# Turning the adjacency and the activations of a four-layer graph network on VectorE and the DMA queues instead of TensorE

**Trace summary.** How to read it: one execution, slowest core, us unless ns; L and a number is a source line. 1 busy time by engine, 2 the same in 40 slices (tenths; PEclk the granted TensorE clock), 3 DMA queues, 4 the chain that set the end, 5 groups by cost and what they waited for, 6 DMA issues and landing times.

```text
span 2520.3 us, 37993 instructions
## 1 busy us (share of the span) xinstructions
PE 2423.3 (96%) x13948; PEld 1308.2 (52%) x13948; DVE 1247.0 (49%) x2254; ACT 594.2 (24%) x943; POOL 111.1 (4%) x193
## 2 busy tenths in 40 slices
PE   7197999999999999999999999999999999999998
PEld 4043555555555555555555555555555555544443
DVE  3886666664444444444444445555555554433323
ACT  2584222223222212222223222222222222300000
POOL 0110000002000000000001000000000000100000
PEclk9598999999999999999999999999999999999999
DMA  8674555541111111111111011111111111023332
GB/s 301 251 262 136 177 168 170 173 145 63 40 45 44 42 37 44 44 38 38 44 49 45 17 45 45 44 44 37 42 44 44 33 42 57 0 87 121 132 111 95
DMA packets 73917, 214.01 MB, mean 85 GB/s; under 512 B 6810, under 2 KB 40602, under 8 KB 67026
## 3 DMA queue, kind: packets, MB, share of 16 engines
q1 hardware_dynamic: 73150, 208.12, 24.8%
q0 software_dynamic: 720, 5.24, 0.5%
HBM read 170.83 MB, written 42.51 MB: 85 GB/s over the span
## 4 chain that ended last, share of the span: by engine, by line
PE 79%; issue 13%; DVE 4%; DMA 2%; ACT 0%; POOL 0%; SPq 0%; POOLq 0%; DVEq 0%
PE bank L592 36%; PE bank L619 24%; PE bank L571 6%; PE bank L553 6%; PE bank L602 5%; DMA arow<-in_adj 2%; DVE deg L856 2%; PE bank L501 1%; PE bank L539 1%; DMA v<-in_L_gnn_Wk 1%; DVE v L967 0%; DVE xmax L905 0%; PE bank L494 0%; DVE w L896 0%; DVE pT L896 0%
## 5 line engine op out<-in xcount | busy, mean ns | idle before, releaser
L592 PE MATMUL bank<-v,pT 128*128 128x512 f16 x4224 | 966.3, 380 | 3.6 <-DVE v L967 2.1
L592 PEld LDWEIGHTS bank<-v,pT 128*128 128x128 f16 x4224 | 413.7, 98 | 434.0 <-issue 3.3
L619 PE MATMUL bank<-xT,qT 128*128 128x512 f16 (+1 forms) x3168 | 631.1, 354 | 0.5 <-DVE qT L1005 0.5
L619 PEld LDWEIGHTS bank<-xT,qT 128*128 128x128 f16 x3168 | 293.2, 98 | 293.4 <-DVE qT L1005 1.0
L592 PE MATMUL bank<-v,arow 128*128 128x512 f16 x1408 | 304.1, 379 | 0.0
L984 DVE SCALAR_TENSOR_TENSOR pT<-bank,pT 128x512 f16<-128x512 f32 (+1 forms) x264 | 169.5, 642 | 223.8 <-ACT pT L751 223.8
L751 ACT ACTIVATE pT<-bank 128x512 f16<-128x512 f32 (+1 forms) x264 | 148.2, 561 | 555.2 <-PE bank L571 555.2
L553 PE MATMUL bank<-w,xT 128*128 128x512 f16 x1056 | 244.4, 382 | 9.5 <-DVE xT L955 9.0
L571 PE MATMUL bank<-ident,arow 128*128 128x128 f32 x1452 | 224.1, 273 | 11.7 <-DVE pT L984 10.8
L592 PEld LDWEIGHTS bank<-v,arow 128*128 128x128 f16 x1408 | 137.8, 98 | 166.1
L571 PEld LDWEIGHTS bank<-ident,arow 128*128 128x128 f32 x1452 | 180.8, 141 | 80.5 <-DVE pT L984 11.3
(11 more groups left out here) (129 smaller groups left out, 1224.3 us busy)
## 6 DMA issues: line engine op xcount, KB each, us to landing
arow<-in_adj SPq DMA_DIRECT2D x63, 768.0 KB, 4.2
arow<-in_adj SPq DMA_DIRECT2D x63, 586.0 KB, 3.8
arow<-turned_adjacency SPq DMA_DIRECT2D x22, 1408.0 KB, 6.2
arow<-in_adj SPq DMA_DIRECT2D x21, 1354.0 KB, 6.5
turned_adjacency<-pT SPq DMA_DIRECT2D x110, 256.0 KB, 2.5
xrow<-in_x SPq DMA_DIRECT2D x1, 5376.0 KB
out_x<-xrow SPq DMA_DIRECT2D x21, 256.0 KB
split_weights<-pT POOLq DMA_DIRECT2D x3, 1024.0 KB, 4.1
```

The lines of the kernel that those rows point to most:

```text
L592: last = nc.tensor.matmul(out_bank[s][:, :], left, v16[:, k, vh, :], start=(k == 0 and ph + vh == 0), stop=(k == TILES - 1))
L619: last = nc.tensor.matmul(score_bank[c % 3][:, 0:w], qT[:, s, qh, k, :], xT[:, xh, k, 512 * c:512 * c + w], start=(n == 0), stop=(n == 3 * ...
```

**Timings so far.**

- Median of 3 runs: 2519.12 us (2515.39 to 2520.12)
- The profiled execution: 2522.46 us, its span 2520.3 us
- TensorE busy (matmuls): 2423.3 us, 96%
- VectorE busy: 1247.0 us, 49%
- ScalarE busy: 594.2 us, 24%
- Turning matmuls of the row tiles (L571): 1452, 224.1 us
- Exponentials of one tile on ScalarE (L769): 2634 ns, 44 of them
- Bytes moved by DMA: 214.01 MB, mean 85 GB/s

**Reference program.**

```python
deg = jnp.maximum((adj != 0).astype(jnp.float32).sum(-1), 1.0)
# layer 0: dis = (adj.sum(1) + 1e-8) ** -0.5
x = _layernorm(x + ((dis[:, None] * adj * dis[None, :]) @ x) @ W.T + b)
# layer 1
x = _layernorm(x + softmax((x @ W_Q) @ (x @ W_K).T * adj * scale) @ (x @ W_V))
# layer 2: q, k, v = x @ W.T + b
x = _layernorm(x + softmax(q @ k.T * scale + adj + adj) @ v)
# layer 3: dinv = rsqrt(deg)
x = _layernorm(x + relu((dinv * (adj + I) * dinv @ x + x) @ W + b))
```

**Change tried.** TensorE no longer turns anything but the weights and the first x. VectorE turns each 32x32 block of a row tile in place of its strip (`flip`, into `blocks`), and sixteen DMAs within SBUF, each of 32 partitions and 2816 bytes a partition, put the blocks into the strips where they belong (`columns`): eight for the first half of the rows, issued by SP, eight for the second half, issued by ScalarE. High and low parts are then taken from SBUF in halves. `blocks` and `columns` exist once. After layers 0, 1 and 2, x is flipped by VectorE too, stored to memory in four DMAs a tile and fetched turned. x no longer stays in SBUF: GpSimd's queue loads and stores it a tile at a time. Layer 3 loads and turns the adjacency itself; layer 0's turned parts are not stored. The counts of nonzeros move from layer 0 to layer 1. There are four score banks instead of three. In the start, x comes ahead of the adjacency, is turned and in part projected before the sums, and the sums use six buffers.

```diff
-                def turn_group(t, s, g):
-                    ...
-                    for n, k in enumerate(blocks(g)):
-                        last = nc.tensor.transpose(b[:, n * P:(n + 1) * P], arow[:, s, k * P:(k + 1) * P], ident[:, :])
-                    last.then_inc(me.group_turned, 1)
...
+            def flip(l, t, s):
+                if is_attention[l]:
+                    dve.wait_ge(exps_done, (l - 1) * TILES + t + 1)
+                else:
+                    dve.wait_ge(a_in[s], a_loaded(l, t, s))
+                for h in range(2):
+                    at_least(dve, moved[h], (l * TILES + t) * MOVED)
+                dve.sem_inc(flip_taken, 1)
+                nc.vector.transpose(blocks[:, :, 0:TILES - 1, :].rearrange("p g k n -> p k g n"),
+                                    arow[:, s, 0:MAIN].rearrange("p (k g n) -> p k g n", g=GROUPS, n=SQ))
+                for c in range(len(TAIL_COPIES)):
+                    last = nc.vector.transpose(blocks[:, c, TILES - 1, :], arow[:, s, MAIN:MAIN + SQ])
+                last.then_inc(flipped, 1)
...
+            def move(l, t, s):                      # SP
+                sp.wait_ge(flipped, l * TILES + t + 1)
+                ...
+                at_least(sp, half_lo[0], l * TILES + t)
+                ...
+                for i in (0, 1):
+                    for g in range(GROUPS):
+                        sp.dma_start(columns[g * SQ:(g + 1) * SQ, i, :, :],
+                                     blocks[i * SQ:(i + 1) * SQ, g, :, :]).then_inc(moved[0], 16)
...
+                def move_second_half(t, l=l):       # ScalarE
+                    act.wait_ge(flipped, l * TILES + t + 1)
+                    at_least(act, half_lo[1], l * TILES + t)
+                    for i in (2, 3):
+                        for g in range(GROUPS):
+                            act.dma_start(columns[g * SQ:(g + 1) * SQ, i, :, :],
+                                          blocks[i * SQ:(i + 1) * SQ, g, :, :]).then_inc(moved[1], 16)
...
+                def split_hi_of(t, s, l=l):         # ScalarE
+                    ...
+                    for h in range(2):
+                        act.wait_ge(moved[h], (l * TILES + t + 1) * MOVED)
+                        nc.scalar.activation(half_of_pT(s, h), columns[:, 2 * h:2 * h + 2, :, :], ACT.Copy, scale=factor)\
+                            .then_inc(half_hi[h], 1)
...
+                def split_lo_of(t, s, halves_=(0, 1), l=l):
+                    ...
+                    for h in halves_:
+                        dve.wait_ge(half_hi[h], l * TILES + t + 1)
+                        for i in (2 * h, 2 * h + 1):
+                            rows_i = slice(i * SQ, (i + 1) * SQ)
+                            nc.vector.scalar_tensor_tensor(pT[:, s, TILES:BLOCKS, rows_i], columns[:, i, 0:TILES - 1, :], factor,
+                                                           pT[:, s, 0:TILES - 1, rows_i], ALU.mult, ALU.subtract)
+                        ...
...
+                def rows(t, s, l=l):                # VectorE
+                    ...
+                    if is_attention[l] and not is_tail(t):
+                        for c in range(CHUNKS):
+                            if c == 0 and not first:
+                                update(t - 1, 1 - s)
+                            take_scores(t + 1, 1 - s, c)
+                            if c == 2 and not last:
+                                query_low(t + 2, s)
+                            if c in (1, 2):
+                                split_lo_of(t, s, (c - 1,))
+                            if c:
+                                chunk_max(t + 1, 1 - s, c - 1)
+                            if not first:
+                                if c == 3:
+                                    normalise(t - 1, 1 - s)
+                                if c == 4:
+                                    flip_x(t - 1, 1 - s)
+                        chunk_max(t + 1, 1 - s, CHUNKS - 1)
+                        row_max(t + 1, 1 - s)
+                        flip(l, t + 1, 1 - s)
+                        if l == 1 and not last:
+                            nonzero(t + 2, s)
+                        return
+                    ...
+                    if not last:
+                        flip(l, t + 2, s)
+                    if not is_tail(t):
+                        split_lo_of(t + 1, 1 - s)
+                    if not first:
+                        update(t - 1, 1 - s)
+                        normalise(t - 1, 1 - s)
+                        if l == 0:
+                            flip_x(t - 1, 1 - s)
...
+            def store_turned(l, t, s):              # SP
+                sp.wait_ge(x_flipped, l * TILES + t + 1)
+                ...
+                for i in range(GROUPS):
+                    whole_tile = xt_dram[l, bass.ds(t, 1), :, i * P:(i + 1) * P].rearrange("a (g q) n -> (a q) g n", g=GROUPS)
+                    sp.dma_start(whole_tile, xt[i * SQ:(i + 1) * SQ, s, :].rearrange("p (g n) -> p g n", g=GROUPS))\
+                        .then_inc(xt_out[s], 16)
```

More of the change, by code:

```diff
@@ L53, with is_tail @@
 RSQRT_D = float(D) ** -0.5
-FIRST, LAST = 2, TILES - 2
-PRESTAGED = 4
+FIRST, LOOP_END, LAST = 4, TILES - 4, TILES - 2
 TAIL_COPIES = (0, 32, 64)
-X_LOADS = 1 + len(TAIL_COPIES)
-def loaded(t, s):
-    return (t - s) * 8 + 16 * (len(TAIL_COPIES) if isinstance(t, int) and t == TILES - 1 else 1)
+SUM_SLOTS = 6
+SQ = 32
+PROJECTED = TILES // 3
+SUMMED_AT = (7, 14)
+GROUPS = P // SQ
+X_RING = 5
+X_EARLY = 13
+MOVES = 8
+def is_tail(t):
+    return isinstance(t, int) and t == TILES - 1
 def width(c):
     return min(512, N - 512 * c)
-def blocks(g):
-    return range(4 * g, min(4 * g + 4, TILES))
 def at_least(engine, semaphore, value):
@@ L174, in graph_layers @@
[L174 to L181, removed]
+                 m16[:, :, :, :].rearrange("p h k n -> p (h k n)").bitcast(F32)]
+        blocks_flat = blocks[:, :, :, :].rearrange("p g k n -> p (g k n)")
+        columns_flat = columns[:, :, :, :].rearrange("p g k n -> p (g k n)")
@@ new lines, in graph_layers, with x_group, x_first @@
+        pT_whole = pT[:, :, :, :].rearrange("p s b n -> p (s b n)").bitcast(F32)
+        X_FIRST = (5, 5, 10)
+        def x_group(g):
+            where = (blocks_flat, columns_flat, pT_whole)[g]
+            return where[:, 0:X_FIRST[g] * D].rearrange("p (t n) -> p t n", t=X_FIRST[g])
+        def x_first(t):
+            for g, many in enumerate(X_FIRST):
+                if t < many:
+                    return x_group(g)[:, t, :]
+                t -= many
+            return xr[:, t, :]
@@ L275, in graph_layers @@
[L275 to L285 removed]
+        pads_zero = sem("pads_zero")
+        flip_taken = sem("flip_taken")
+        w16_in = sem("w16_in")
@@ new lines, in graph_layers @@
+        m16_in = sem("m16_in")
+        x_back = [sem(f"x_back{r}") for r in range(X_RING)]
+        a_in = [sem(f"a_in{s}") for s in range(2)]
+        flipped = sem("flipped")
+        half_hi = [sem(f"half_hi{h}") for h in range(2)]
+        half_lo = [sem(f"half_lo{h}") for h in range(2)]
+        third_lo = [sem(f"third_lo{h}") for h in range(2)]
+        counted = sem("counted")
+        moved = [sem(f"moved{h}") for h in range(2)]
+        flip_due = sem("flip_due")
+        used = sem("used")
@@ new lines, in graph_layers @@
+        out_taken = sem("out_taken")
+        v_ready = sem("v_ready")
+        v_kept = sem("v_kept")
+        v_hi = sem("v_hi")
+        v_lo = sem("v_lo")
+        q_ready = sem("q_ready")
+        q_hi = sem("q_hi")
+        q_step = sem("q_step")
+        q_lo = sem("q_lo")
+        scores_ready = sem("scores_ready")
+        scores_taken = sem("scores_taken")
+        max_step = [None, sem("max_step1"), sem("max_step2")]
+        rowmax_ready = sem("rowmax_ready")
+        exps_done = sem("exps_done")
@@ new lines, in graph_layers, with a_loaded @@
+        norm_step = [sem(f"norm_step{l}") for l in LAYERS]
+        var_ready = sem("var_ready")
+        rstd_ready = sem("rstd_ready")
+        row_done = sem("row_done")
+        dotted = sem("dotted")
+        x_flipped = sem("x_flipped")
+        xt_out = [sem(f"xt_out{s}") for s in range(2)]
+        xn_out = [sem(f"xn_out{s}") for s in range(2)]
+        xr_in = [sem(f"xr_in{s}") for s in range(2)]
+        XR_TAIL = 16 * len(TAIL_COPIES)
+        A_TAIL = 16 * len(TAIL_COPIES)
+        def a_loaded(l, t, s):
+            return per_slot(l, t, s, 16, A_TAIL)
@@ L291, in _, with row, col @@
+        def row(buf, t):
+            return buf[:, t, :] if isinstance(t, int) else buf[:, bass.ds(t, 1), :].rearrange("p a n -> p (a n)")
+        def col(buf, t):
+            return buf[:, t:t + 1] if isinstance(t, int) else buf[:, bass.ds(t, 1)]
         @block.sync
@@ L313, in first_pass @@
-            def first_pass(t, s):
-                row0 = first_row(t)
-                at_least(sp, summed_abs, t - 1)
-                at_least(sp, summed, t - 1)
```

(280 more changed lines are left out.)

931 lines of the change are left out of this document (325 added, 606 removed).

**Outcome.** New time over old: 1.0638, so slower.

The changed kernel takes 2678.61 us in the median (2677.48 to 2679.43, 4 runs) beside 2518.24 us for the kernel before (4 runs): a ratio of 1.0638, 95% interval 1.0619 to 1.0656. It is 160 us slower.

The account below looks back on a forecast made before the run. TensorE bounds the kernel before; afterwards a serial turning loop was expected to. Layer 0 wins 24 us, layer 3 loses 27, attention wins 22, x returns 28, layer ends cost 20: 27 us less, 2490 us, range 2400 to 2600.

Parts of the forecast that it names:

- TensorE bounds the kernel, and a tile's turning costs it 2.4 us: All layers of the kernel before: TensorE always busy; a row tile's 22 turnings occupy it about 2.4 us.
- The floor: TensorE's least time per row tile without turnings: about 29.8 us in layers 1 and 2, 13.8 in 0 and 3.
- An attention tile takes 31 to 32 us, since the loop of flip, moves and parts binds: Layers 1 and 2: a serial loop, including 16 us of VectorE work, sets the tile time; 22 us won over 44 tiles.
- 20 for their ends: Ends of layers 1 and 2: a longer chain there costs about 20 us.
- The turnings of x give back 28 us, and the start stays: Turning x on TensorE, 0.43 us for each of 66 tiles, goes away, returning 28 us; the start is unchanged.
- Moves of 6 to 7 us, so about 15 us a tile in layers 0 and 3: Moves within the serial loop of layers 0 and 3: 24 us won in layer 0, 27 us lost in layer 3.
- The chain: Turning as one serial loop: flip (3.5 us), moves (6 to 7), split into parts (low parts 3.9), flip again.
- The strongest other side: Moves and adjacency load collide: attention tiles 34 us, layer 3's 17, near 2600 us; no own chance, slower overall 0.37.

**Why the prediction was wrong.**

The main cause: in layers 0 and 3 every tile's adjacency load was issued in the middle of the moves that the next flip waits for. With the load issued only after the moves had landed, all work kept, the kernel took 2483.24 us in place of 2678.61; with the load cut to 64 KB it took 2494.86. The collision is 195 us, more than the whole loss of 160. The prediction's sum put it at nothing: it priced the moves as if no load were under way.

The time moved in these stages (span of each by its first and last matmul, in windows of 5 us, so good to some 3 us):

| | before | after |
|---|---|---|
| start, to the first product with v | 208 | 215 |
| layer 0, row tiles | 363 | 448 |
| layers 1 to 3, projections | 206 | 195 |
| layers 1 and 2, row tiles | 1431 | 1370 |
| layer 3, row tiles | 311 | 450 |

- **TensorE bounds the kernel, and a tile's turning costs it 2.4 us.** Right for the kernel before and for the attention layers: a tile went from about 32.1 to 30.2 us, and TensorE stayed busy there. The floor was put at 29.8.
- **An attention tile takes 31 to 32 us, since the loop of flip, moves and parts binds.** A little too dark; the terms that it names add up to 30.2 to 31.2. The moves were slower than the 6 to 7 us put down (907.3 to 916.0 in one tile of layer 1, 8.7 us), but from the low parts to the row maximum it was 13.7 us in that tile, not 16, and TensorE was busy without a gap from 813 to 1357 us and from 1562 to 2076. The two layers gave back 61 us, where 22, less 20 for their ends, had been expected.
- **The turnings of x give back 28 us, and the start stays.** Too good: the projections got 11 us shorter and the start 7 us longer. No run asks why.
- **Moves of 6 to 7 us, so about 15 us a tile in layers 0 and 3.** This is the step that failed: the moves were mis-sized, because their overlap with the adjacency load was left out. (Flip, moves and low parts add up to 13.4 to 14.4; the 15 has some slack in it.) The chain was right: in a layer 3 tile of 19.3 us the flip took 3.3 us (3.5 predicted), the low parts 4.0 (3.9), and then the loop waited for the second half of the moves. That last term measured 11.9 us. The estimate came from the median of 110 stores of 256 KB, 2.5 us, with the issue priced at 0.45 us. An issue took 0.62 to 0.67 us on average, so that eight issues and a landing come to 7 to 8 us, and 7.0 were measured where no load was near. The other 5 us are the load: ScalarE's last four moves, the first of them issued half a microsecond ahead of it, landed in 6.8 us in the median, the moves up to then in 2.8. Where load and moves were kept apart, the second half took 7.0 us in layer 3, and a tile about 14.6 there and 15.5 in layer 0, in place of 19.9 and 20.0. On the 42 tiles that have a load behind their moves this makes about 205 us, and the kernel got 195 us faster. The other misses nearly cancel, which is luck: without the collision the kernel took 2483 us, where 2490 had been predicted.
- **The strongest other side** was that moves and load collide, with attention tiles of 34 us, layer 3 tiles of 17 and 2600 us in all. The cause was named there, but laid mostly on the attention layers, and too small for layer 3, where a tile took 19.9 us. In the attention layers it cost nothing, since TensorE had no gap: there both halves are issued together, at 907.3 and 907.5, and the load at 913.1 meets only their end. In layers 0 and 3 the second half waits for its low parts and starts 2 us later, and nothing hides it.

What the trace before could have told: it gives a load 6.5 us to landing, and in the changed kernel SP issues it right after its eight moves, 3.6 us of issues at 0.45. ScalarE's eight start one half's low parts later, 2 us, so their issues end some 1.5 us after the load's, and the last of them meet it. The overlap could be laid out on a time line from these numbers; adding up durations one by one could not show it. The price stood there too. In layer 0 of the kernel before, SP issues a tile's load in two parts from 325.26 on and stores turned parts around it. By the view of the tile `turned_adjacency`, first the two stores ahead of it, then the one just behind it, at 326.50:

```profile
DMA to landing us min/median/max: 2.1/2.3/2.4
...
DMA to landing us min/median/max: 5.8/5.8/5.8
```

The median of 2.5 us over all 110 stores hides that a transfer issued behind a load took more than twice as long.

The Trainium skill, page "DMA: Bandwidth & Descriptors", section "Issuing engines are not separate DMA queues", says that DMAs started by different engines run on the same 16 DMA engines and interleave, so that a second issuer saves only time of issuing. The traces agree: issued on ScalarE's queue while SP's load was under way, moves took up to 7.3 us to land; in a run that issued all sixteen moves of a tile on SP's queue ahead of the load, they took 2.1 us in the median and 3.9 at most. That run took 2624.95 us.

**What to carry to other kernels.**

When a transfer on one queue is on the critical loop, look at what the other queues issue while it is under way: here a second queue shortened the issue, not the engines' work, and a large prefetch issued in between took the gain and more. A median over many transfers can hide the few that meet a large one, so read the time to landing of those that do. Put a prefetch that has slack behind a wait for the landing of the urgent transfers; here one such wait was worth 195 us of 2679. Work taken off a busy engine is only won where the new loop is shorter than what is left on that engine, so lay out the loop stage by stage with the transfers of all queues on one time line.

**What the runs showed of the hardware.**

- A flip of 128x2688 float32 elements in 32x32 blocks took 2.98 us, as long as a plain VectorE pass over 2708 (2.96).
- An issue of a move of 32 partitions and 88 KB took 0.62 to 0.67 us on SP and ScalarE, longer than the 0.34 to 0.45 us for an adjacency load of 128 partitions.
- In one layer 3 tile the moves issued behind a 1354 KB load took 6.7 to 7.3 us to land, those ahead of it 2.2 to 3.0; from the load's issue at 2422.4 to 2428 the DMA engines' share was 1.01 to 1.05.
- The waiting also showed in TensorE's granted clock. Behind a gap of 4.2 us it was 0.63 on average from 2425 to 2428, between the full 2.4 GHz and the lower 1.2, and the 64 matmuls took 15.66 us; behind a gap of 0.3 us, with the load moved, it was 1.00 and they took 13.97. This did not lengthen the tile: the flip that ends it waited for the moves, for 6.25 us.
